# First node stage of a graph network: turned input tiles, gamma and centred rows in PSUM, neighbour rows added by an identity product

### What does this kernel compute?

```python
def _layernorm(x, axis=-1, eps=1e-05):
    m = jnp.mean(x, axis=axis, keepdims=True)
    v = jnp.var(x, axis=axis, keepdims=True)
    return (x - m) / jnp.sqrt(v + eps)

# first layer (_L0_gnn_ref); src and dst are edge_index[0] and edge_index[1]
msg = h[dst] @ W_neigh.T + b_neigh
neigh = jax.ops.segment_sum(msg, src, num_segments=n)
deg = jnp.maximum(jax.ops.segment_sum(jnp.ones(src.shape, h.dtype), src, num_segments=n), 1.0)
neigh = neigh / deg[:, None]
out = jax.nn.relu(h @ W_self.T + b_self + neigh)
x = h + out
mean = jnp.mean(x, axis=-1, keepdims=True)
var = jnp.mean(jnp.square(x - mean), axis=-1, keepdims=True)
return (x - mean) * jax.lax.rsqrt(var + LN_EPS) * ln_gamma + ln_beta
# and around it
x = _layernorm(x + _L0_gnn_ref(x, ...), axis=-1)
```

### Which lines change?

The host passes a second copy of x in which every tile of 128 nodes is already turned. The first node stage gets programs of its own. Its transposes are gone, and the high part (ScalarE) and the low part (now GpSimd) read the turned tile from SBUF. The neighbour rows are added by a 13th matmul, a float32 product of the identity with the gathered rows, into the product's bank. VectorE no longer adds them. Gamma is placed once in a PSUM bank, and the centred rows go to another one. The square roots and reciprocals of the inner and the outer normalisation are taken together, two columns at a time, three tiles apart. In every normalisation the squares take the sum of the row instead of its mean (scale -D, undone in the square root), the means leave GpSimd for VectorE, and the stages after the first node stage have no mean step.

```diff
+            def load(sp, t):
...
+                sp.dma_start(xt[:, t.slot], x_turned[bass.ds(t.times(1), 1)].rearrange("o p c n -> p (o c) n"))\
+                    .then_inc(xt_landed.sem(t), 16)
+                if t.has(UNROLL):
+                    sp.wait_ge(y_done.sem, y_done.upto(t, UNROLL))
+                    sp.wait_ge(x_plus_beta.sem, x_plus_beta.upto(t, UNROLL))
+                sp.dma_start(xs[0:n, t.slot, :], x_dram[bass.ds(t.times(P), n), :])\
+                    .then_inc(x_landed.sem(t), 16)
...
+                def low(t):
+                    pool.wait_ge(node_high_done.sem, node_high_done.upto(t))
+                    if t.has(2):
+                        pool.wait_ge(node_product_done.sem, node_product_done.upto(t, 2))
+                    nc.gpsimd.tensor_tensor(lo[:, t.half], xt[:, t.slot], hi[:, t.half].bitcast(F32),
+                                            ALU.subtract).then_inc(node_low_done.sem, 1)
...
-                if inner:
-                    in_steps(pool, NT, [(0, fetch), (2, add_beta), (3, norm1("mean", pool)),
-                                        (6, norm2("mean", pool)), (8, norm2("shift", pool))])
+                in_steps(pool, NT, [(0, fetch), (0, low), (3, add_beta)])
...
-                    stages = [(9, norm2("apply", act)), (0, high), (4, norm1("squares", act)),
-                              (7, norm2("squares", act)), (4, norm1("std", act)), (7, norm2("std", act))]
+                in_steps(act, NT, [(0, high), (3, inner_squares), (3 + OUTER, outer_squares), (4 + OUTER, apply),
+                                   (3, std, OUTER), (5, split_weights)])
...
+                    nc.vector.scalar_tensor_tensor(centered_bank[:], y[:, t.slot, :], neg_mean[:, t.slot:t.slot + 1],
+                                                   gamma_bank[:], ALU.add, ALU.mult).then_inc(scaled_gamma.sem, 1)
...
+                    nc.vector.scalar_tensor_tensor(
+                        y2[:, t.slot, :], centered_bank[:], rstd_both[:, t.slot, 0:1], xb[:, t.slot, :],
+                        ALU.mult, ALU.add, accum_out=sums[:, t.slot, 1:2]).then_inc(y2_done.sem, 1)
...
-                    stages = [(2, preact), (8, norm2("rstd", dve)), (0, low), (5, norm1("rstd", dve)),
-                              (2, residual), (4, center), (5, outer)]
+                in_steps(dve, NT, [(4, rstd, OUTER), (3, mean), (4 + OUTER, shift), (5, outer), (2, residual),
+                                   (4, center), (6, weights.early(weights.low_chunk, dve))])
...
+                def product(t):
+                    pe.wait_ge(node_low_done.sem, node_low_done.upto(t))
+                    if t.has(2):
+                        pe.wait_ge(y_done.sem, y_done.upto(t, 2))
+                    split_product(product_bank[t.half][:], hi[:, t.half], lo[:, t.half], slot, ends=False)
+                    pe.wait_ge(node_gathered.sem(t), node_gathered.landed(t))
+                    nc.tensor.matmul(product_bank[t.half][:], ident[:], g[:, t.slot, :], start=False, stop=True)\
+                        .then_inc(node_product_done.sem, 1)
+
+                in_steps(pe, NT, [(1, product)])
...
             def squares(act, t):
-                act.wait_ge(norm.mean.sem, norm.mean.upto(t))
-                nc.scalar.activation(junk[:, t.half, :], y[:, t.slot, :], ACT.Square, bias=column(t, NEG_MEAN),
-                                     accum_out=column(t, SQUARES)).then_inc(norm.squares.sem, 1)
+
+                act.wait_ge(y_ready.sem, y_ready.upto(t))
+                nc.scalar.activation(junk[:, t.half, :], y[:, t.slot, :], ACT.Square, bias=column(t, SUM),
+                                     scale=-float(D), accum_out=column(t, SQUARES)).then_inc(norm.squares.sem, 1)
```

More of the change, by code:

```diff
@@ L35, in turn, with back, within @@
         return whole if isinstance(self.loop, int) else self.loop * size + whole
+    def back(self, n):
+        return Tile(self.loop, self.offset - n)
+    def within(self, n):
+        return not isinstance(self.loop, int) or self.offset < n
     def has(self, back):
@@ L79, in in_steps @@
 def in_steps(eng, n, stages):
-    deepest = max(lag for lag, _ in stages)
+    stages = [(lag, stage, *more, 0)[:3] for lag, stage, *more in stages]
+    deepest = max(lag + more for lag, _, more in stages)
     first = -(-(deepest + UNROLL) // UNROLL)
@@ L87, in straight @@
         for s in steps:
-            for lag, stage in stages:
-                if 0 <= s - lag < n:
+            for lag, stage, more in stages:
+                if 0 <= s - lag < n + more:
                     stage(Tile(0, s - lag))
@@ L97, in in_steps, with build @@
         for j in range(UNROLL):
-            for lag, stage in stages:
+            for lag, stage, _ in stages:
                 stage(Tile(i, j - lag))
     straight(range(last * UNROLL, n + deepest))
-def build(nc, x, src, dst, edge_weight, w_self0, b_self0, w_neigh0, b_neigh0, gamma, beta,
+def build(nc, x, x_turned, src, dst, edge_weight, w_self0, b_self0, w_neigh0, b_neigh0, gamma, beta,
           w_self1, b_self1, w_neigh1, b_neigh1, w_neigh2, w_qkv, out):
@@ L581, in build @@
         x_plus_beta = Count(sem("x_plus_beta"))
+        xt_landed = slots("xt_landed")
+        gamma_placed = sem("gamma_placed")
+        both_std = Count(sem("both_std"))
+        both_rstd = Count(sem("both_rstd"))
         scaled_gamma = Count(sem("scaled_gamma"))
@@ L596, in close @@
             def close(self, n, counts=None):
-                for count in counts or (self.mean, self.squares, self.std, self.rstd, self.scale, self.applied):
+                for count in counts or (self.squares, self.std, self.rstd, self.scale, self.applied):
                     count.close(n)
@@ L693, in split_product @@
                                             start=(c == 0 and a is hi and w is w_hi),
-                                            stop=(c == DC - 1 and a is lo))
+                                            stop=(ends and c == DC - 1 and a is lo))
             return last
@@ L870, in vector @@
                                        (7, norm("rstd", dve)), (5, residual), (7, norm("shift", dve)),
-                                       (2, low), (5, norm("mean", dve)), (1, run_sums),
+                                       (2, low), (1, run_sums),
                                        (7, weights.early(weights.low_chunk, dve))])
@@ L921, in edge_programs, with first_node_programs, outer_slot, load_first @@
             return sync, gpsimd, scalar, vector, tensor, close
+        def first_node_programs(ph, x_dram, y_dram, slot, jobs):
+            OUTER = 3
+            assert OUTER < UNROLL
+            xs = sb("x0", [P, UNROLL, D], F32, ph)
+            xt = sb("xt0", [P, UNROLL, DC, P], F32, ph)
+            g = sb("g0", [P, UNROLL, D], F32, ph)
+            cur = sb("cur_n0", [P, UNROLL], I32, ph)
+            hi = sb("x_hi0", [P, 2, DC, P], F32R, ph)
+            lo = sb("x_lo0", [P, 2, DC, P], F32R, ph)
+            y = sb("y0", [P, UNROLL, D], F32, ph)
+            xb = sb("xb", [P, UNROLL, D], F32, ph)
+            y2 = sb("y_outer", [P, UNROLL, D], F32, ph)
+            done = sb("done00", [P, UNROLL, D], F32, ph)
+            junk = sb("junk_n0", [P, 2, D], BF16, ph)
+            gamma_beta = sb("gamma_beta0", [P, 2, D], F32, ph)
+            sums = sb("sums_n0", [P, UNROLL, 2], F32, ph)
+            neg_mean = sb("neg_mean0", [P, UNROLL], F32, ph)
+            squares_both = sb("squares0", [P, UNROLL, 2], F32, ph)
+            std_both = sb("std0", [P, UNROLL, 2], F32, ph)
+            rstd_both = sb("rstd0", [P, UNROLL, 2], F32, ph)
+            shift_outer = sb("shift0", [P, UNROLL], F32, ph)
+            product_bank = [pb(f"pp_n0{k}", [P, D], F32, ph) for k in range(2)]
+            gamma_bank = pb("p_gamma", [P, D], F32, ph)
+            centered_bank = pb("p_centered", [P, D], F32, ph)
+            weights = WeightSplit(ph, jobs)
+            def outer_slot(t):
+                return (t.offset + OUTER) % UNROLL
+            def load(sp, t):
+                n = NREST if isinstance(t.loop, int) and t.offset == NT - 1 else P
+                if t.has(UNROLL):
+                    sp.wait_ge(node_low_done.sem, node_low_done.upto(t, UNROLL))
+                sp.dma_start(xt[:, t.slot], x_turned[bass.ds(t.times(1), 1)].rearrange("o p c n -> p (o c) n"))\
+                    .then_inc(xt_landed.sem(t), 16)
+                if t.has(UNROLL):
+                    sp.wait_ge(y_done.sem, y_done.upto(t, UNROLL))
+                    sp.wait_ge(x_plus_beta.sem, x_plus_beta.upto(t, UNROLL))
+                sp.dma_start(xs[0:n, t.slot, :], x_dram[bass.ds(t.times(P), n), :])\
+                    .then_inc(x_landed.sem(t), 16)
+            def load_first(sp):
+                for k, b in enumerate((gamma, beta)):
+                    sp.dma_start(gamma_beta[:, k, :], b.partition_broadcast(P)).then_inc(node_consts_in.sem, 16)
+                for n in range(UNROLL):
```

(176 more changed lines are left out.)

60 lines of the change are left out of this document (17 added, 43 removed).

### What does the profiler show before the change?

One profiled execution on the slowest core, in us unless ns is written; L12 is line 12 of the kernel. 1 busy time (PEld: TensorE's weight loads), 2 busy tenths in 40 slices (PEclk: granted clock), 3 DMA queues, 4 the chain that ended last, 5 costly groups with the idle time before them and its releaser, 6 DMA issues. The chain is left out here.

```text
span 1772.1 us, 30537 instructions
## 1 busy us (share of the span) xinstructions
PE 1464.6 (83%) x6654; PEld 1109.9 (63%) x6654; DVE 1317.9 (74%) x3397; ACT 895.8 (51%) x2091; POOL 969.1 (55%) x1440
## 2 busy tenths in 40 slices
PE   2759997878787659999999949994999999299993
PEld 1348875555555448878788837663788887266661
DVE  8969868878788858867777748884455555979994
ACT  2312126666666631138788857774333333246664
POOL 2743328888888733325555547885433330047775
PEclk9769999999999969999999979997999999599996
DMA  2046544555555445449999965564687774023332
GB/s 107 2 149 198 164 135 141 168 170 167 171 170 171 139 166 183 163 157 321 316 314 327 309 244 169 181 186 155 219 248 238 246 240 143 0 67 110 108 115 79
DMA packets 143605, 312.54 MB, mean 176 GB/s; under 512 B 20145, under 2 KB 25305, under 8 KB 143301
## 3 DMA queue, kind: packets, MB, share of 16 engines
q1 hardware_dynamic: 100836, 181.02, 30.2%
q0 software_dynamic: 42720, 130.99, 24.6%
HBM read 192.88 MB, written 123.98 MB: 179 GB/s over the span
## 5 line engine op out<-in xcount | busy, mean ns | idle before, releaser
L692 PE MATMUL pp_n<-w_hi,x_hi 128*128 128x512 f32 x632 | 263.1, 416 | 42.6 <-DVE y L1087 39.1
L692 PE MATMUL pp_n<-w_hi,x_lo 128*128 128x512 f32 x632 | 249.5, 395 | 0.0
L692 PE MATMUL pp_n<-w_lo,x_hi 128*128 128x512 f32 x632 | 249.4, 395 | 0.0
L666 POOL DMA_INDIRECT g<-neigh_rows,cur_n x158 | 157.5, 997 | 130.0 <-POOL cur_n L657 125.6
L692 PE MATMUL pp_e<-w_hi,edge_hi 128*128 128x512 f32 x480 | 201.9, 421 | 7.9 <-DVE y L858 7.5
L692 PE MATMUL pp_e<-w_hi,edge_lo 128*128 128x512 f32 x480 | 191.2, 398 | 0.0
L692 PE MATMUL pp_e<-w_lo,edge_hi 128*128 128x512 f32 x480 | 191.2, 398 | 0.0
L796 ACT ACTIVATE edge_hi<-sums 128x512 fp32r<-128x512 f32 x120 | 75.3, 628 | 225.1 <-DVE sums L829 224.9
L829 DVE TENSOR_TENSOR_SCAN sums<-same_run,sums,pt_e 128x128 f32<-128x128 f32 (+1 forms) x468 | 185.5, 457 | 1.9 <-PE pt_e L888 0.2
L692 PEld LDWEIGHTS pp_n<-w_hi,x_hi 128*128 128x128 f32 x632 | 118.7, 188 | 80.2 <-DVE x_lo L1066 40.5
L1066 DVE TENSOR_TENSOR x_lo<-pt_n,x_hi 128x512 fp32r<-128x512 f32 x158 | 108.6, 688 | 66.6 <-ACT x_hi L1041 66.6
(11 more groups left out here) (208 smaller groups left out, 4130.8 us busy)
## 6 DMA issues: line engine op xcount, KB each, us to landing
values<-done SPq DMA_DIRECT2D x234, 256.0 KB, 4.2
neigh_rows<-rows SPq DMA_DIRECT2D x80, 256.0 KB, 2.0
x<-in_x SPq DMA_DIRECT2D x78, 256.0 KB, 2.9
x<-values SPq DMA_DIRECT2D x78, 256.0 KB, 4.1
pair<-values SPq DMA_DIRECT2D x39, 512.0 KB, 5.1
out_x<-pair SPq DMA_DIRECT2D x39, 512.0 KB, 3.9
w_stage<-in_L_gnn_W SPq DMA_DIRECT2D x3, 1024.0 KB, 5.5
node_row<-sorted_src_row SPq DMA_DIRECT2D x40, 64.5 KB, 3.1
```

The lines of the kernel that those rows point to most:

```text
L666: nc.gpsimd.indirect_dma_start(to[:, t.slot, :], None, x_dram, bass.IndirectOffsetOnAxis(ap=cur[:, t.slot:t.slot + 1], axis=0))\
L692: last = nc.tensor.matmul(bank, a[:, c, :], w[slot][:, c, w_cols], start=(c == 0 and a is hi and w is w_hi), stop=(c == DC - 1 and a is lo))
```

### What were the times without the change?

| what | value |
|---|---|
| median of three runs | 1779.85 us (1778.51 to 1784.68) |
| span of the profiled execution | 1772.1 us |
| busy: TensorE, VectorE, ScalarE, GpSimd | 1464.6, 1317.9, 895.8, 969.1 us |
| first node stage, first start of `y` to last start of `done` | 256.1 to 626.9 us |

### What was expected?

The prediction took GpSimd to bound the first node stage. From 1779.85 us it subtracted 8 (steady tiles), 2 (tail) and 4 (attention) to reach 1766 us, 8 in 10 between 1748 and 1784.

### Did it help?

About level: a run takes 0.31% more time than it did.

The kernel after the change takes 1784.51 us (median of 12 runs, 1780.83 to 1786.96). The kernel before, in 12 runs beside it, takes 1778.95 us (1776.21 to 1785.28). The ratio is 1.0031, with a 95% interval of 1.0019 to 1.0043: a little slower, where 0.992 was forecast. The profiled execution has a span of 1785.1 us against 1772.1 us.

The account below looks back on a forecast made before the run.

Parts of the forecast that it names:

- GpSimd bounds the stage, and what it gives up in means it takes back in the subtraction: First node stage: GpSimd sheds about 1.35 us a tile, gains a subtraction of 1.33, and still needs about 4.5 us.
- the 1.35 us a tile: First node stage: GpSimd time per tile that the change was said to remove, for both mean products and the shift.
- the six figures that were added to 300.0 us: GpSimd's window before the change: beta addition 83.0, gather 64.7, idle before it 53.8, means 44.9 and 42.4, index copy 11.2.
- GpSimd's period as the bare sum of its operations: First node stage: 0.18 + 0.83 + 1.00 + 1.28 + 1.33 is 4.61 us, about 4.5 with overlap; period falls about 0.1 us.
- the strongest way to the other side: First node stage: GpSimd's large passes stall on turned load or high half; 0.3 us a tile costs 24 us, ending at 1790.
- GpSimd, not TensorE, bounds the ramp: Start of the first node stage: the first product comes some 4 us later, but no cost was put in the sum.
- The tail: End of the first node stage: fewer lags between last gather and last store, giving perhaps 2 us.
- 4 us for the means taken out of later stages: Attention: of ScalarE's 51.8 us wait for the mean, 4 us is saved; nothing for the other later stages.
- The identity product off the critical path: First node stage, TensorE: 12 product matmuls plus one float32 product of 0.593 us stay well under 4.5 us.

### Why was the prediction wrong?

The main cause of the measured outcome: GpSimd set the pace of the first node stage before and after the change, and in its new step it was held up by a load. The turned tile's load stood in SyncE's queue behind a row load that waits for GpSimd's own beta addition. It landed too late for ScalarE's high half, and GpSimd's subtraction waited 23.3 us in 63 tiles (a window of 300 us). With that load moved ahead of the row load and nothing else touched, the wait was 1.5 us in 67 tiles and the kernel took 1761.22 us, 0.9907 of before, where the change as made took 1.0031. That one order of issue turned a gain into a loss.

- **GpSimd bounds the stage, and what it gives up in means it takes back in the subtraction: right.** The subtraction took 1.270 us there (1.327 was reckoned), and the steps almost without a wait came every 4.497 us once the load was ahead (about 4.5 was reckoned). With the subtraction alone put back on VectorE the kernel took 1713.57 us (two runs near 1702, two near 1724) and a tile 3.995 us, paced by VectorE, so the freed TensorE and VectorE time was real and could not reach the end while GpSimd needed 4.5 us. One reading was off without harm: the 1.35 us a tile put down for both means and the shift are the two means alone (0.701 and 0.653 us); the shift's 0.180 us, 11.5 us in the window, stood in none of the six figures that were added to 300.0 us. The Trainium skill, GPSIMD Engine Reference, section 3.1, gives an addition of two float32 tensors of 2,048 columns as 1.96 times slower on GpSimd than on VectorE. The traces come near it: 1.270 us against 0.691 us for the subtraction of the kernel before, on VectorE with one operand in PSUM, a ratio of 1.84.
- **The step that failed: GpSimd's period as the bare sum of its operations.** The prediction named a stall on the turned tile's load as the strongest way to the other side, with 0.3 us a tile, and gave slower a chance of 0.14, but its sum put the wait of the subtraction for that load at nothing. It was 23.3/63 = 0.37 us a tile. In the steady part the period was 4.812 us, where 4.681 before was to fall by about 0.1, so 9.3 us were lost there in place of 8 gained; with the load ahead it was 4.497 us, and 71 times the difference is 22.4 us, nearly the 23.3 us between the two medians. The order could be read from the diff: the row load's wait for the beta addition of four tiles back stands between two loads of turned tiles. That this is too late shows only in the trace after the change: from the end of that addition 1.49 us of issues, 4.6 us to ScalarE's start and 0.63 us for the high half make about 6.7 us, against one step of 4.5 us and the 2.0 us of index and gather.
- **"GpSimd, not TensorE, bounds the ramp", and so a later first product at no cost: half right.** The first eight tiles took 29.73 us against 23.31 us. GpSimd's own steps grew, since the subtraction is in them too: the first two took 3.20 and 3.23 us where they had taken 1.97 and 1.98. And TensorE did hold it once. The first product started 4.7 us later, counted from the first index copy, after TensorE had stood idle for 6.82 us, and it ran at a granted clock of 0.50 (257 to 261 us; the level of 1.2 GHz), a matmul every 0.43 us instead of 0.23; before the change the clock read 1.00 there. The third tile's high half waits for that product, and GpSimd stood 1.79 us. The load ahead did not shorten the ramp (29.55 us), the subtraction on VectorE did (19.58 us).
- **The tail: right in direction, too small.** From the last index copy to the next stage's first it fell from 27.88 to 19.68 us, 8.2 us where 2 were reckoned.
- **4 us for the means taken out of later stages: not there.** In attention ScalarE waited 47.8 us for the residual where it had waited 51.8 us for the mean, and everything behind the first node stage took 1141.0 us against 1138.3 us in the two profiles (1140.2 to 1142.7 us in those of the three variants).
- **The identity product off the critical path: right, though its price was not.** It was reckoned as one float32 product of 0.593 us; it is two matmuls, 1.02 us a tile. With it undone and the rows added by VectorE the kernel took 1788.32 us and the stage was as long as with it (391.21 against 391.04 us).
- **That the kernel with the load ahead comes near the forecast is in part luck.** It took 1761.22 us where 1766 was forecast, but the steady part gained 13.1 us for the 8 reckoned and the tail 8.9 for 2, the ramp lost 6.2 us that were not reckoned, and the 4 us of the later stages did not come.

### What carries over to other kernels?

When one engine sets the pace, add up its new step, and then follow backwards what each operation in it waits for, through the queue that issues the load: a load without need to wait should not stand behind one that waits for the pace-setter itself. Work moved onto the pace-setting engine is paid in full, however much the others are relieved. And a removed step gains only if what it waited for is not late as well.

### What did the runs show of the hardware?

VectorE's passes with both tensor operands in SBUF stretched where they met one of GpSimd's 128x512 passes, and those with an operand in PSUM did not. Centring before the change (both in SBUF), the addition of the outer residual before it (both in SBUF too), and centring after it (gamma in PSUM), by line:

```profile
L1096 DVE SCALAR_TENSOR_TENSOR centered<-y,stats,gamma_beta x79: 732/1147/2064, 263.5 to 618.7; 128x512 f32<-128x512 f32 x79
L1107 DVE SCALAR_TENSOR_TENSOR y_outer<-centered,stats,xb x79: 736/740/752, 268.5 to 621.9; 128x512 f32<-128x512 f32 x79
```

```profile
L1116 DVE SCALAR_TENSOR_TENSOR p_centered<-y,neg_mean,p_gamma x79: 748/751/756, 270.4 to 636.9; 128x512 f32<-128x512 f32 x79
```

Two operands in SBUF are thus not enough. The timeline before the change shows what is needed besides:

```profile
439.79 1.27 POOL L1017 TENSOR_TENSOR xb<-x,gamma_beta 128x512 f32<-128x512 f32 x1
...
440.47 1.15 DVE L1096 SCALAR_TENSOR_TENSOR centered<-y,stats,gamma_beta 128x512 f32<-128x512 f32 x1
...
441.00 0.66 POOL L617 TENSOR_TENSOR stats<-stats,mean_factor 128x1 f32<-128x1 f32 x1
...
441.54 0.74 DVE L1107 SCALAR_TENSOR_TENSOR y_outer<-centered,stats,xb 128x512 f32<-128x512 f32 x1
441.62 0.70 POOL L617 TENSOR_TENSOR stats_outer<-stats_outer,mean_factor 128x1 f32<-128x1 f32 x1
```

Centring starts during GpSimd's addition and ends 0.56 us after it. So it is in 76 of the 79 tiles, wherever in that pass it started: it ends 0.55 to 0.61 us after the pass. The outer residual starts when only small GpSimd operations are left, keeps its 0.74 us, and it is GpSimd's 128x1 product that lasts until VectorE is done: these products took 0.65 and 0.70 us in the stage but 0.18 us at best. Some 1.0 us of the 1.35 us a tile that the means cost GpSimd was thus time beside VectorE's passes (an estimate from these durations); whether gamma in PSUM alone, with the means left on GpSimd, would have given it back was not tried.

The same shows in the subtraction put back on VectorE, with both operands in SBUF: 0.679 us at best and 1.640 us in the median, while GpSimd's addition stayed at 1.29 us. The Trainium skill, GPSIMD Engine Reference, section 1 (Specifications), says that GpSimd shares its SBUF interfaces with VectorE and that VectorE's instructions with two SBUF inputs contend there; these rows agree.

After the change the gather of neighbour rows came to land later: a median of 5.1 us after its issue against 3.6 us, with the DMA share of the window (300 to 600 us) at 0.71 against 0.55. The share alone does not set it: with the subtraction back on VectorE it was 0.81 and the median 4.3 us (300 to 540 us). TensorE had room for the later gather; it waited 3.3 us for it in 11 tiles of that window.

With the identity product removed TensorE was busy for 212.86 of 300 us, and the granted clock of that window read 0.90, between its two levels; with it, 245.21 us and 1.00, the level of 2.4 GHz. Whether that has a part in the slower median of that kernel was not tested.
